# A gated cross-attention and feed-forward kernel: attention steps in groups of two heads by two halves, first scores between the last projections, first output batch inside the last step

## The diff under test

Steps come in groups of four: two heads for batches 0, 1, 4, 5, then the same two heads for batches 2, 3, 6, 7. The first two steps then need only the first four batches that were projected, and the last two steps only the second half. Units 0 to 3 of the scores are issued between the last two batches' projections. The key stack loads go from ScalarE's program to SyncE's, behind `load_m`. The raw and split halves of the turned bias get a second buffer, and the loads of bias, seed and turned parts are issued at other places of ScalarE's program. The first output batch is read, projected and normalised inside the last step; two more `project_out` halves stand around `rank(0)`.

```diff
+        def head(e):
+            return 2 * (e // 4) + e % 2
+        def half_of(e):
+            return e % 4 // 2
+        def slot(e):
+            return SLOTS[e % 4]
...
 SyncE
             for i in range(B):
...
-                if i == 5:
+                if i == 4:
...
                         load_stack(0, s)
+                if i == 6:
+                    for s in range(2):
+                        load_stack(1, s)
...
             for s in range(2):
-                load_stack(1, s)
-            for t in range(SPLIT):
-                sp.dma_start(seed_t[:, 0, t], bias_tv[0][:, SPLIT + t]).then_inc(seed_in[0], 16)
+                load_stack(2, s)
             store_m(0)
             load_m(0)
-            for t in range(PIECES):
-                sp.dma_start(bias_q[:, 1, t], bias_v[1][:, t]).then_inc(bias_in[1], 16)
-            for s in range(2):
-                load_stack(2, s)
...
             for e in range(STEPS):
...
                         load_query_stack(e + 3, s)
                 if e + 1 < STEPS:
                     load_m(e + 1)
+                if e + 3 < STEPS:
+                    for s in range(2):
+                        load_key_stack(e + 3, s)
...
+                if e >= 1:
+                    store_values(e - 1)
+                if e == STEPS - 2:
+                    for u in range(2):
+                        sp.wait_ge(o_stored[u], STORED * (STEPS // 2 - 1))
+                    for i in range(2):
+                        load_values(i)
 ScalarE
+                if i == B - 1:
+                    for t in range(SPLIT):
+                        act.dma_start(raw_odd[:, t], bias_tv[1][:, t]).then_inc(raw_in[1], 16)
...
+                if i == B - 2:
+                    act.wait_ge(w_low, 4)
+                    for t in range(PIECES):
+                        act.dma_start(bias_q[:, 1, t], bias_v[1][:, t]).then_inc(bias_in[1], 16)
...
             for n in range(UNITS):
...
-                load_ahead(h, r)
-                if n // 8 + 3 < STEPS and n % 8 < 4:
-                    load_key_stack(n // 8 + 3, n % 8)
+                load_ahead(n // 8, n % 8)
 VectorE
+                if i == B - 2:
+                    bias_scores(0)
+                if i == B - 1:
+                    bias_scores(2)
                 low_part(1, i)
+                if i == B - 2:
+                    bias_scores(1)
...
+            bias_scores(3)
+            bias_scores(4)
+            low_part(0, B - 1)
...
-            turn_values(STEPS - 1)
             ffn_weights()
-            split_values(0)
+            first_values()
+            read_values(STEPS - 2)
+            invert_sums(STEPS - 2)
+            turn_values(STEPS - 2)
             residual(0)
-            split_values(1)
             statistics(0, x1[:, 0], x1_done, 1, half_stats3, moments3)
             roots(0, root3_done, rstd3)
             normalise(0, xn3, x1[:, 0], xn3_done)
+            read_values(STEPS - 1)
+            invert_sums(STEPS - 1)
+            split_values(1)
+            turn_values(STEPS - 1)
 TensorE
+                if i == B - 2:
+                    pe.wait_ge(mask_copied, 16 * 4)
+                    scores(0)
+                if i == B - 1:
+                    pe.wait_ge(v_copied, B)
+                    scores(2)
+                query_half(0)
+                if i >= B - 2:
+                    scores(1 if i == B - 2 else 3)
+                query_half(1).then_inc(qk_done[0], 1)
...
             for w in range(PERIODS):
...
+                if w == PERIODS - 3:
+                    pe.wait_ge(biased, 2 * UNITS)
+                    project_out(0, 0, 2)
+                if w == PERIODS - 2:
+                    project_out(0, 2, 2)
...
-            pe.wait_ge(biased, 2 * UNITS)
-            project_out(0)
             pe.wait_ge(exp_done, UNITS)
-            project_out(1)
             turn_normalised(0)
+            project_out(1, 0, 2)
             rank(0)
+            project_out(1, 2, 2)
```

More of the change, by code:

```diff
@@ L112, in flamingo_kernel @@
             rT = sb("rT", [P, S], stack=phase)
+            sb("behind_rT", [P, 10, S], stack=phase)
             x3 = sb("x3", [P, 2, TT, D], stack=phase)
@@ L140, in flamingo_kernel @@
             xT_l = sb("xT_l", [P, J, S], F32R, stack=phase)
+            x_in = sb("x_in", [P, 2, TT, D], stack=phase)
+            c_in = sb("c_in", [P, 2, J, S], stack=phase)
             wT_h = sb("wT_h", [P, 3, J, D], F32R, stack=phase)
@@ L193, in flamingo_kernel @@
         bias_in = [sem(f"bias_in{u}") for u in range(2)]
-        raw_in = sem("raw_in")
+        raw_in = [sem(f"raw_in{u}") for u in range(2)]
         seed_in = [sem(f"seed_in{u}") for u in range(2)]
@@ L430, in _ @@
                     if i == 2:
-                        sp.wait_ge(o_stored[1], STORED * (STEPS // 2))
+                        for u in range(2):
+                            sp.wait_ge(o_stored[u], STORED * (STEPS // 2))
                     load_values(i + 2)
@@ L533, in _ @@
             for e in range(STEPS):
-                h = e // 2
+                h = 2 * (e // 4) + e % 4 + 1
+                more = e % 4 in (1, 2) and h < H
                 if e + 1 < STEPS:
                     split_m(e + 1)
-                if e % 2 and h + 2 < H:
-                    split_bias(h + 2)
+                if more:
+                    split_bias(h)
                 if e:
                     divide(e - 1)
-                if e % 2 and h + 2 < H:
-                    split_rest(h + 2)
-                if e == STEPS - 1:
+                if more:
+                    split_rest(h)
+                if e == STEPS - 2:
                     pool.wait_ge(rows_done, 1)
@@ L705, in seed @@
                 copy(ps[:, T_BANK + 2:T_BANK + 4, :], src).then_inc(seeded, 1)
+            act.wait_ge(qk_low[1], B)
+            act.wait_ge(qk_low[0], B)
+            for u in range(2):
+                act.wait_ge(parts_stored[1][u], 16 * (B // 2))
+            for t in range(SPLIT):
+                load_seed(0, t)
+            for u in range(2):
+                act.wait_ge(parts_stored[0][u], 16 * (B // 2))
             seed(1)
+            for t in range(SPLIT):
+                load_seed(1, t)
+            for c in range(TT):
+                load_turn(1, c)
             for n in range(UNITS):
-                h, r = n // 16, n % 16
                 exponentials(n)
@@ L851, in bias_scores @@
                                                    scalar=LOWEST, op0=ALU.add, op1=ALU.max, accum_out=mx[:, e % 2, col:col + 1]).then_inc(biased, 1)
+            for i in range(B):
+                if 0 < i < B - 1:
+                    dve.wait_ge(xn_done, i)
+                    roots(i + 1, root_done, rstd_done)
+                if i < B - 1:
+                    x_parts(i)
+                if i == 0:
+                    roots(1, root_done, rstd_done)
+                if i:
+                    low_part(0, i - 1)
+                if i == B - 1:
+                    x_parts(i)
+                if i + 1 < B:
+                    ctx_parts(i + 1)
+                if i == 0:
+                    weight_low(3, 3)
+                if i == B - 2:
+                    bias_scores(0)
+                if i == B - 1:
+                    bias_scores(2)
+                low_part(1, i)
+                if i == B - 2:
+                    bias_scores(1)
+                if i + 2 < B:
+                    statistics_x(i + 2)
+            bias_scores(3)
+            bias_scores(4)
+            low_part(0, B - 1)
             def turn_m(e):
@@ L883, in _ @@
             dve.wait_ge(qk_low[0], B)
-            for i in range(AHEAD):
+            for i in range(IN_PRE - 1, AHEAD):
                 bias_scores(i)
@@ L902, in _, with first_values @@
                     gate_rows()
+            def first_values():
+                dve.wait_ge(n_loaded[0], VALUE_LOADS)
+                for j in range(J):
+                    ins = nc.vector.tensor_scalar(n_h[:, j, :], n_in[:, 0, j, :], bv_col[:, j:j + 1], None, ALU.add)
+                ins.then_inc(n_first, 1)
+                dve.wait_ge(n_first, 1)
+                for j in range(J):
+                    ins = nc.vector.scalar_tensor_tensor(out=n_l[:, j, :], in0=n_in[:, 0, j, :], scalar=bv_col[:, j:j + 1],
+                                                         in1=n_h[:, j, :].bitcast(F32), op0=ALU.add, op1=ALU.subtract)
+                ins.then_inc(n_low, 1)
             def split_values(i):
-                dve.wait_ge(n_high, i + 1)
+                dve.wait_ge(n_high, i)
                 for j in range(J):
@@ L1039, in scores @@
                                      k_st[at:at + ROWS_S, u, pair, :], start=True, stop=True).then_inc(scores_done, 1)
+            for i in range(B):
+                if 0 < i < B - 1:
+                    turn_tokens(i)
+                pe.wait_ge(w_low, 1)
+                project_values(i)
+                if i in (0, B - 1):
+                    turn_tokens(i)
```

(30 more changed lines are left out.)

249 lines of the change are left out of this document (108 added, 141 removed).

## The program it belongs to

```python
# x: 8 x 512 x 256, ctx: 8 x 512 x 256, 16 heads of 16, relative bias 1 x 16 x 512 x 512
def xattn(query, key, value, key_padding_mask, relative_bias, Wq, bq, Wk, bk, Wv, bv, Wo, bo):
    q = split_heads(query @ Wq.T + bq)
    k = split_heads(key @ Wk.T + bk)
    v = split_heads(value @ Wv.T + bv)
    scores = einsum('bhqd,bhkd->bhqk', q, k) / sqrt(DH) + relative_bias
    scores = where(key_padding_mask[:, None, None, :], scores, -inf)
    out = einsum('bhqk,bhkd->bhqd', softmax(scores), v)
    return merge_heads(out) @ Wo.T + bo

def ffn(x, U1, V1, b1, U2, V2, b2):
    return (gelu((x @ U1) @ V1 + b1) @ U2) @ V2 + b2

x = x + tanh(g_xattn[0]) * xattn(layernorm(x), ctx, ctx, mask, ...)
x = x + tanh(g_ffn[0]) * ffn(layernorm(x), ...)
```

## The kernel as it stood

| | before |
|---|---|
| time, median of 3 runs | 714.99 us (713.96 to 715.45) |
| time of the profiled execution | 711.58 us |
| span of its profile | 709.8 us |
| TensorE busy | 610.2 us (86%) |
| VectorE busy | 536.9 us (76%) |
| ScalarE busy | 513.5 us (72%) |
| granted TensorE clock, 80 to 100 us / 105 to 140 us / 160 to 540 us | 1.00 / 0.50 / 1.00 |
| granted TensorE clock, 550 to 560 / 560 to 565 / 565 to 570 us | 0.80 / 0.71 / 0.66 |
| DMA share, 80 to 95 us / 160 to 500 us | 1.05 / 0.80 to 0.82 |
| a key stack load (`k_st<-qk_parts_dram`), median from issue to landing | 4.1 us |
| TensorE busy in the last step, 540 to 550 us | 7.76 us of 10 |
| VectorE busy in the last step, 540 to 550 us | 1.68 us of 10 |

### Profiler output for the unedited kernel

The page is one execution under the profiler, slowest core; times in us unless marked ns, Lnnn a source line. Parts: engine busy times, 40 slices in busy tenths (PEclk is TensorE's granted clock), DMA queues, the critical chain, the costliest instruction groups (busy, mean ns, idle before and its releaser), DMA issues.

```text
span 709.8 us, 12582 instructions
## 1 busy us (share of the span) xinstructions
PE 610.2 (86%) x4188; PEld 293.3 (41%) x4188; DVE 536.9 (76%) x1450; ACT 513.5 (72%) x601; POOL 218.4 (31%) x292
## 2 busy tenths in 40 slices
PE   8869974699998899899899899899988489888896
PEld 7658851233333333333233333333332346555563
DVE  4736657578998898998989989989971467776752
ACT  4647740479999899898998999899899255444443
POOL 5441112032441441441341341342302145332320
PEclk9989985579999999999999999999999799999999
DMA  6668993677797797797787788778624302233301
GB/s 207 215 221 288 359 363 125 162 167 193 188 238 192 174 222 187 176 223 189 175 211 194 182 203 204 183 186 215 145 75 128 132 2 90 89 90 89 90 30 59
DMA packets 80498, 121.73 MB, mean 172 GB/s; under 512 B 21545, under 2 KB 35241, under 8 KB 80434
## 3 DMA queue, kind: packets, MB, share of 16 engines
q10 hardware_dynamic: 34464, 61.49, 34.4%
q1 hardware_dynamic: 45842, 59.41, 29.1%
q0 software_dynamic: 128, 0.03, 0.0%
HBM read 78.39 MB, written 29.88 MB: 153 GB/s over the span
## 4 chain that ended last, share of the span: by engine, by line
PE 29%; DVE 19%; issue 17%; ACT 16%; DMA 8%; POOL 4%; ACTq 4%; SPq 2%; DVEq 0%; POOLq 0%
ACT p_sb L694 10%; PE ps L971 9%; PE ps L1074 6%; PE ps L1038 5%; ACT ps L568 4%; ACTq L686 3%; DVE t_sb L850 3%; PE ps L1049 3%; PE ps L1061 2%; DVE n_l L907 2%; DVE xn L779 2%; DMA c_in<-in_ctx_dram 2%; DVE mx L850 2%; DMA q_st<-m_rows_dram 2%; DVE stats L762 2%
## 5 line engine op out<-in xcount | busy, mean ns | idle before, releaser
L850 DVE CUSTOM_DVE_ANT_0 t_sb<-ps,bias_q 128x512 f32<-128x512 f32 x512 | 329.5, 686 | 51.0 <-PE ps L1038 29.3
L694 ACT ACTIVATE p_sb<-ps 128x1024 f32<-128x1024 f32 x256 | 251.5, 1021 | 43.2 <-PE ps L1061 29.0
L1038 PE MATMUL ps<-k_st,q_st 49*128 49x512 f32 x512 | 133.2, 518 | 35.8 <-DVE mx L850 20.6
L568 ACT ACTIVATE ps<-seed_t 128x1024 f32<-128x1024 f32 x128 | 131.8, 1030 | 26.4 <-DVE mx L850 21.4
L1074 PE MATMUL ps<-p_sb,v_all 128*17 128x512 f32 x1024 | 136.4, 605 | 0.7 <-ACT p_sb L694 0.7
L1061 PE MATMUL ps<-q_st,k_st 51*128 51x512 f32 x512 | 109.7, 449 | 21.6 <-ACT ps L568 19.9
L1038 PEld LDWEIGHTS ps<-k_st,q_st 49*128 49x128 f32 x512 | 50.1, 193 | 128.6 <-DVE mx L850 99.7
L1049 PE MATMUL ps<-turn,ident 96*32 96x512 bf16 x1024 | 81.2, 389 | 0.0
L1061 PEld LDWEIGHTS ps<-q_st,k_st 51*128 51x128 f32 x512 | 49.2, 189 | 72.5 <-ACT ps L568 67.3
L489 POOL TENSOR_TENSOR o_turned<-o_turned,o_recip 128x256 f32<-128x256 f32 x32 | 19.9, 623 | 151.9 <-DVE o_recip L868 151.9
L1049 PEld LDWEIGHTS ps<-turn,ident 96*32 96x32 bf16 x1024 | 29.5, 98 | 81.5 <-issue 54.1
(11 more groups left out here) (109 smaller groups left out, 894.6 us busy)
## 6 DMA issues: line engine op xcount, KB each, us to landing
bias_q<-xattn_relative_bias_dram ACTq DMA_DIRECT2D x56, 256.0 KB, 5.2
turn<-parts_t ACTq DMA_DIRECT2D x60, 192.0 KB, 3.7
qk_parts_dram<-even_parts SPq DMA_DIRECT2D x8, 1024.0 KB, 6.4
q_st<-qk_parts_dram SPq DMA_DIRECT2D x64, 128.0 KB, 4.1
values_dram<-o_sb SPq DMA_DIRECT2D x32, 256.0 KB, 3.8
seed_t<-in_bias_turned_dram ACTq DMA_DIRECT2D x30, 256.0 KB, 3.6
k_st<-qk_parts_dram ACTq DMA_DIRECT2D x58, 128.0 KB, 4.1
raw_t<-in_bias_turned_dram ACTq DMA_DIRECT2D x28, 256.0 KB, 4.9
```

The source lines that it names most:

```text
L568: return nc.scalar.activation(dst, src, ACT.Identity)
L694: nc.scalar.activation(p_sb[:, n % RING], ps[:, bank:bank + 2, :], ACT.Exp).then_inc(exp_done, 1)
L850: nc.vector.tensor_tensor_reduce(out=t_sb[:, s, :], in0=ps[:, score_bank(j), :], in1=bias_q[:, h % 2, qt, :], scale=1.0, scalar=LOWEST, op ...
L1038: nc.tensor.matmul(ps[:, score_bank(2 * i + s), :], q_st[at:at + ROWS_S, u, pair, qt * P:(qt + 1) * P], k_st[at:at + ROWS_S, u, pair, :], ...
```

## On the chip

Run time went up by 4.8%.

The changed kernel takes 750.66 us (median of 4 runs, 748.02 to 759.32) against 715.22 us of the kernel before beside it: a ratio of 1.0483, with a 95% interval of 1.0446 to 1.0519. It is slower by some 35 us, where 696 us had been forecast.

The account below looks back on a forecast made before the run. The prediction took the kernel to be bound by different things in three phases, the change acting mostly on the two borders between them: 715 - 12 - 11 + 6 = 698, less 2 for the clock: 696 us, between 681 and 710.

Parts of the forecast that it names:

- first border: From last projection result (100.7 us) to first exponential (133.91): about 16 us earlier, about 4 given back, 12 in the sum.
- second border: From last exponential (550.42 us) to first feed-forward matmuls (576.4): about 11 remain, exponentials delayed some 4, net 11 saved.
- steps: Steady steps, 13.0 us from one store of the maxima to the next: 0.2 us more each, 6 in all.
- clock: At 0.50 over most of the first border, it should recover sooner, for 2 us more saved.
- a loop that binds: Key loads on SyncE behind the maxima: loop of 13 to 14 us; strongest counter-case 13.9 in 30 steps, about 718 us.
- 5.4 + 1.4 + 4.1 + 3: Key loop in us: store to end of maxima's loads, four keys' issue before the last starts, landing, scores to next store.

## Afterwards

### Why the prediction was wrong

The forecast was 715 - 12 (first border) - 11 (second border) + 6 (steps) - 2 (clock) = 696 us. It saw that the key loads could close a loop that binds, and gave that loop far too small a price.

**The steps: 0.2 us each forecast, 1.45 measured.** This is the main cause of the outcome: the four key stack loads of a step went from ScalarE's queue to SyncE's, behind the loads of the score maxima. They now lie in a loop: maxima stored, query and maxima and key loads issued (5.8 us), the last key load landing (4.85 us on average in the 21 steps where it lies on the chain of work that ended last), scores, bias, new maxima (3.9 us). That is 14.6 us, and the mean step went from 13.06 to 14.51 us, some 41 us over 28 steps. The loop was forecast as one through the maxima; in 15 of the 21 steps it came back into SyncE's queue through the slot that the turned scores free, 0.6 us behind the maxima in the step read out. With those loads alone moved, the kernel before went from 714.55 to 755.73 us. The forecast had worked the loop out as 13 to 14 us, from 5.4 + 1.4 + 4.1 + 3, and then counted only 13.2 for a step. Two errors are in that. A loop of 13.9 us, its own sum, already asks for 0.9 us a step and not for 0.2. And its terms were too small: 4.1 us is the median landing of all key loads, while what ends the wait is the last of four behind six others, and from the first scores of a step to the store pass 3.5 us and not 3 in the kernel before (319.04 to 322.54 us). In the changed kernel they take 3.9, for the granted clock, 1.00 until TensorE had stood still for 2.39 us, was 0.50 from 324 to 327 us. Over the steps TensorE is busy 12.4 us a step instead of 11.9 (323.92 and 346.18 us in the 380 us shown below), so by this estimate up to 0.5 of the 1.45 us are slower matmuls.

**What the forecast left out: ScalarE's load places in the groups of four.** I had put the grouping at nothing and counted the freed queue of ScalarE as a gain. With the key loads put back on ScalarE, the kernel still took 740.57 us (730.31 in the execution traced, with a step of 14.13 us). There, steps with a seed, a turned part and a key load issued behind one activation (0.36 + 0.60 + 0.60 us against 1.03 us) took 14.7 to 15.0 us and the others 13.2 to 13.5; with seeds and raw loads moved later the step was 13.79 us and the time 730.61, with 13.9 us of waits for bias loads left. With the bias loads of 14 of the 16 heads left out as well, the step was still 13.63 us, against 13.06. An activation behind three issues did start 0.72 us late, but how the rest divides between load places, the grouping and DMA traffic stays open. Two causes overlap: the key loop alone gives a step of 14.58, the rest of the change alone 14.13, both together 14.51. So the key loop binds the changed kernel and its loads alone cost as much as the whole change, but taking the loop away alone does not make the change pay.

**The first border: 12 us forecast, 1.1 us lost.** The step that failed was that the first exponential would come some 16 us earlier for work done early. The early scores wait, in TensorE's order, for a stack that took 8.59 us to land in a stretch with a DMA share of 1.05, and the projections behind them waited too: the last part was stored at 114.30 us instead of 102.13. The first maxima were ready at 120.63 us, against 119.55 before. Their small store, which stood behind eight stack loads in SyncE's order, was issued 3.8 us later and took 6.77 us to land instead of 1.41. In the kernel before, these loads stood behind the maxima and were themselves the last to land; the change only exchanged the two. I had seen the share of 1.05 and put 4 us on it. With both borders in the old order of work, but the stack loads still ahead of the store, the first exponential came 3.2 us earlier, at 131.85 us.

**The second border: 11 us net forecast, about 2.5 measured.** The stretch after the last exponential did shrink, by 11.2 us. But the exponentials were held up by 8.7 us (7.87 + 0.78) in the last step instead of 4. What I took for the cost was TensorE's extra matmuls, which took 2.9 and 1.7 us. What had been put at nothing is the trip of the values through DRAM: stored at 575.55, read back at 588.07, and TensorE waiting 5.43 us in order. The 2.5 us are uncertain, for the stretch after the last exponential differs by up to 8 us between kernels with the same program there. With both borders in the old order, the time up to the last exponential and the time after it traded 5.5 against 4.6 us.

**The clock: 2 us forecast to be gained.** At the first border it did come back sooner: the granted clock was 0.50 from 120 to 140 us in both kernels, and from 145 to 150 us 0.88 instead of 0.52. But it fell in the steps, where it had been at full speed. The windows of 160 to 540 us show it (us, busy by engine in the order PE, PEld, DVE, ACT, POOL, granted clock, DMA share, GB/s), of the kernel before and of the changed one:

```profile
160.00:540.00 380.00, 346.18 (x2792) 119.23 (x2790) 335.87 (x1022) 347.82 (x352) 120.62 (x193) 1.00 0.77 187
```

```profile
160.00:540.00 380.00, 323.92 (x2498) 113.22 (x2498) 307.51 (x937) 309.81 (x313) 116.18 (x184) 0.94 0.70 175
```

### What to carry to other kernels

When a change moves a DMA issue behind a wait, draw the loop that it closes and compare it with the present step: if it is longer, expect to pay the difference in most steps, whatever the busy shares say. Look at every wait of the queue, and not only at the one that you moved the issue behind. Take as landing time what the last load of a burst takes under the stretch's traffic, not the median of all. Work pulled forward into an engine's fixed order costs its own time and also the wait for its inputs, so ask first when those inputs can be there.

### What the runs showed of the hardware that I had not expected

- TensorE's granted clock was lower in the kernels with waits at the step starts. With such waits of up to 3.6 us in the changed kernel its mean from 160 to 540 us was 0.94, and 0.96 in the kernel before with only the key loads moved; it was 0.99 with the key loads back on ScalarE and 1.00 in the kernel before. In the changed kernel TensorE stood still for 3.14 us until 206.82; from 208 to 217 us the granted clock was 0.50, and eight products with the values took 1.91 us, where they had taken 1.05 at 1.00 just ahead. So part of a longer step is slower matmuls: those of the first scores took 534 ns on average, and 504 with the key loads back on ScalarE.

```profile
202.19 1.05 PE L1153 MATMUL ps<-p_sb,v_all 128*17 128x512 f32 x8
...
206.82 0.50 PE L1094 MATMUL ps<-k_st,q_st 49*128 49x512 f32 x2 [3.14 <-DMA k_st<-qk_parts_dram]
...
208.93 1.91 PE L1153 MATMUL ps<-p_sb,v_all 128*17 128x512 f32 x8
```

- A store of 16 KB behind eight stack loads (128 KB each) in the same queue landed 6.77 us after its issue, and 7.49 us in the kernel with the old order at the borders, against 1.41 us with fewer loads around it. The Trainium skill, "DMA: Bandwidth & Descriptors", section "Queues, rings and completion order", says that each DMA engine consumes a queue's descriptors in ring order; the trace agrees with that, though no run here moved that store alone. The traffic differed too (a DMA share of 1.07 from 125 to 130 us, and of 0.28 from 115 to 120 us in the kernel before), so how much is the order and how much the traffic is not shown.
